# Exchanging which engine asks for which load in a 16-channel 2048 x 2048 mixing kernel

### What does this kernel compute?

```python
# x: (1, 16, 2048, 2048) float32; weights: 15 x (16, 16); bias: 15
def _conv(X, weights, bias):
    Y = None
    for i, blocks in enumerate(PARTITIONS):      # the 15 partitions of {in0, in1, out0, out1}
        Yi = einsum(...)                         # X, its transpose, its row, column, diagonal and
        Y = Yi if Y is None else Y + Yi          # total means, its diagonal; each with a 16x16 mix
    return Y + sum(bias)
def _gn(v, G=8, eps=1e-5): ...                   # normalise each group of two channels over its plane
x = x + _conv(_gn(x), weights, bias)
```

### What does the change do?

The sync engine now waits for the mix of each odd unit and then asks for the four loads of the piece that this frees. ScalarE asks for strips instead, four channels at a time and each time after an evacuation: channels 0 to 11 of the block after next behind units 5, 6 and 7, and channels 12 to 15 behind unit 0 of the next block. Sizes, addresses and buffers are the same. The two last blocks need no strips of a later block beyond those.

```diff
@@ -49,6 +49,8 @@
 PAIR_BLOCKS = BLOCKS - DIAG_BLOCKS
 FREE = 2
 LEAD = 4
+STRIPS_NEXT = {5: range(0, 4), 6: range(4, 8), 7: range(8, 12)}
+STRIPS_LATE = range(12, 16)
 PIECE_DMAS = Q * 16
 PIECE_STORES = C * 16
 ALL_DIRECT = BLOCKS * PIECES // 2 * PIECE_STORES
@@ -255,6 +257,10 @@
             eng.dma_start(piece_side(mixed_flat, LOWER, kk, rr),
                           direct_dram(x, at_block, kk, rr)).then_inc(direct_loaded[kk % 2], 16)
 
+        def load_strips(eng, at_block, par, cs):
+            for c in cs:
+                eng.dma_start(channel_side(UPPER, par, c), channel_dram(x, at_block, c)).then_inc(turned_loaded[par], 16)
+
         block = ctx.enter_context(nc.Block())
 
 
@@ -288,32 +294,40 @@
                     tile_free(c, g)
                     load_tile(c, g)
 
-            def load_strips(at_block, par):
-                for c in range(C):
-                    sp.dma_start(channel_side(UPPER, par, c), channel_dram(x, at_block, c)).then_inc(turned_loaded[par], 16)
-
             first = block_of(0, False)
-            load_strips(first, 0)
+            load_strips(sp, first, 0, range(C))
             sp.wait_ge(sums_kept, ROUNDS)
             for kk in range(2):
                 for rr in range(Q):
                     load_rows(sp, first, kk, rr)
             sp.wait_ge(tables_summed, 1)
             sp.wait_ge(along_ready, 4)
-            load_strips(block_of(1, False), 1)
-
-            def strips_after(p, par, diag=False):
-
-                then = place(sp, p + 2, diag)
-                sp.wait_ge(turned_ready, p * UNITS + UNITS)
-                load_strips(then, par)
+            load_strips(sp, block_of(1, False), 1, range(C))
+
+            def block_rows(p, diag=False, next_diag=False, last=False):
+                here = place(sp, p, diag)
+                following = None if last else place(sp, p + 1, next_diag)
+                piece_mixed = [p * UNITS + (2 * kk + 2) for kk in range(PIECES)]
+                if not isinstance(p, int):
+                    piece_mixed = [sp.snap(sp.to_reg(n)) for n in piece_mixed]
+                for kk in range(PIECES // 2 if last else PIECES):
+                    sp.wait_ge(mixed, piece_mixed[kk])
+                    for rr in range(Q):
+                        if kk < PIECES // 2:
+                            load_rows(sp, here, kk + 2, rr)
+                        else:
+                            load_rows(sp, following, kk - 2, rr)
 
             with sp.Fori(0, PAIR_BLOCKS // 2 - 1) as i:
-                strips_after(i * 2, 0)
-                strips_after(i * 2 + 1, 1)
-            with sp.Fori(PAIR_BLOCKS // 2 - 1, BLOCKS // 2 - 1) as i:
-                strips_after(i * 2, 0, True)
-                strips_after(i * 2 + 1, 1, True)
+                block_rows(i * 2)
+                block_rows(i * 2 + 1)
+            block_rows(PAIR_BLOCKS - 2)
+            block_rows(PAIR_BLOCKS - 1, next_diag=True)
+            with sp.Fori(PAIR_BLOCKS // 2, BLOCKS // 2 - 1) as i:
+                block_rows(i * 2, True, True)
+                block_rows(i * 2 + 1, True, True)
+            block_rows(BLOCKS - 2, True, True)
+            block_rows(BLOCKS - 1, True, last=True)
 
 
         @block.gpsimd
@@ -420,18 +434,13 @@
             act.wait_ge(setup_done, 1)
             bias_slices(0, 0, False)
 
-            def evacuate_block(p, par, diag=False, next_diag=False, last=False):
-                here = place(act, p, diag)
-                following = None if last else place(act, p + 1, next_diag)
+            def evacuate_block(p, par, next_diag=False, then_diag=False, left=3, first=False):
+                last = left == 1
+                following = place(act, p + 1, next_diag) if left > 1 else None
+                then = place(act, p + 2, then_diag) if left > 2 else None
                 act.wait_ge(bias_ready, p * 2 + 2)
                 for k in range(UNITS):
                     act.wait_ge(mixed, p * UNITS + (k + 1))
-                    if k % 2 == 1 and (k < 4 or not last):
-                        for rr in range(Q):
-                            if k < 4:
-                                load_rows(act, here, k // 2 + 2, rr)
-                            else:
-                                load_rows(act, following, k // 2 - 2, rr)
                     if k == 1 and isinstance(p, int) and p < 2:
                         act.wait_ge(along_ready, 2 if p == 0 else 4)
                     if k == 1 and not last:
@@ -447,19 +456,25 @@
                         one = nc.scalar.activation(result[:, lo:lo + B], banks[:, m, :], ACT.Identity,
                                                    bias=per_row_now[:, par, k * M_UNIT + m:k * M_UNIT + m + 1])
                     one.then_inc(evacuated, 1)
-
-            evacuate_block(0, 0)
+                    if k == 0 and not first and left > 1:
+                        load_strips(act, following, 1 - par, STRIPS_LATE)
+                    elif k >= min(STRIPS_NEXT) and left > 2:
+                        if k == min(STRIPS_NEXT):
+                            act.wait_ge(turned_ready, p * UNITS + UNITS)
+                        load_strips(act, then, par, STRIPS_NEXT[k])
+
+            evacuate_block(0, 0, first=True)
             evacuate_block(1, 1)
             with act.Fori(1, PAIR_BLOCKS // 2 - 1) as i:
                 evacuate_block(i * 2, 0)
                 evacuate_block(i * 2 + 1, 1)
-            evacuate_block(PAIR_BLOCKS - 2, 0)
-            evacuate_block(PAIR_BLOCKS - 1, 1, next_diag=True)
+            evacuate_block(PAIR_BLOCKS - 2, 0, then_diag=True)
+            evacuate_block(PAIR_BLOCKS - 1, 1, next_diag=True, then_diag=True)
             with act.Fori(PAIR_BLOCKS // 2, BLOCKS // 2 - 1) as i:
                 evacuate_block(i * 2, 0, True, True)
                 evacuate_block(i * 2 + 1, 1, True, True)
-            evacuate_block(BLOCKS - 2, 0, True, True)
-            evacuate_block(BLOCKS - 1, 1, True, last=True)
+            evacuate_block(BLOCKS - 2, 0, True, left=2)
+            evacuate_block(BLOCKS - 1, 1, left=1)
 
 
         @block.tensor
```

### What does the profiler show before the change?

How to read it: one execution, slowest core, us unless ns; L and a number is a source line. 1 busy time by engine, 2 the same in 40 slices (tenths; PEclk the granted TensorE clock), 3 DMA queues, 4 the chain that set the end, 5 groups by cost and what they waited for, 6 DMA issues and landing times. The chain is left out here.

```text
span 3115.8 us, 31519 instructions
## 1 busy us (share of the span) xinstructions
PE 2015.6 (65%) x5594; PEld 691.5 (22%) x5594; DVE 2399.9 (77%) x2102; ACT 1294.0 (42%) x2840; POOL 1699.0 (55%) x2756
## 2 busy tenths in 40 slices
PE   6667666766666656766666666667666765666664
PEld 0000000022222222222222222222222222222222
DVE  7777777768988888888789889888988993454442
ACT  4666666643333333333333333333333333333333
POOL 0000000006767776777677778777677785566566
PEclk7666666668888888888788888888888887887887
DMA  9999999979989999999999999999999999888886
GB/s 404 421 422 421 421 422 421 421 181 247 256 227 256 258 241 255 239 254 248 237 245 254 265 235 259 256 261 267 246 246 247 271 276 224 185 182 181 199 168 97
DMA packets 571707, 842.79 MB, mean 270 GB/s; under 512 B 178190, under 2 KB 473102, under 8 KB 538766
## 3 DMA queue, kind: packets, MB, share of 16 engines
q1 hardware_dynamic: 195856, 421.88, 38.7%
q0 software_dynamic: 220160, 270.38, 35.7%
q10 hardware_dynamic: 155518, 148.97, 20.0%
HBM read 570.75 MB, written 268.44 MB: 269 GB/s over the span
## 5 line engine op out<-in xcount | busy, mean ns | idle before, releaser
L326 POOL DMA_DIRECT2D out<-result x2304 | 1435.2, 623 | 1272.3 <-ACT result L447 851.4
L527 PE MATMUL psum<-mixed_in,mix 128*128 128x512 f32 x2304 | 1323.0, 728 | 831.8 <-ACT result L447 634.5
L447 ACT ACTIVATE result<-psum,per_row_now 128x256 f32<-128x256 f32 x2304 | 869.3, 488 | 1336.3 <-issue 891.5
L619 DVE STREAM_TRANSPOSE mixed_in<-turned 64x2048 f32<-64x2048 f32 x288 | 1057.5, 3672 | 30.3 <-PE psum L533 23.2
L718 DVE STREAM_TRANSPOSE turned<-result 64x2048 f32<-64x2048 f32 x224 | 824.0, 3679 | 215.0 <-ACT result L447 115.8
L527 PEld LDWEIGHTS psum<-mixed_in,mix 128*128 128x128 f32 x2304 | 519.2, 235 | 1526.5 <-issue 1352.8
L474 PE MATMUL psum<-turned,result 128*32 128x512 f32 x2048 | 426.0, 921 | 216.2 <-DMA turned<-in_x 216.2
L574 DVE BATCH_NORM_STATS2 result<-turned 128x6 f32<-128x512 f32 x640 | 394.7, 679 | 0.0
L330 POOL DMA_DIRECT2D out<-turned x448 | 263.7, 589 | 137.0 <-issue 119.8
L533 PE MATMUL psum<-along_now,spread 96*128 96x512 bf16 x1152 | 297.0, 379 | 8.5 <-ACT along_now L418 8.5
L385 ACT ACTIVATE mixed_in<-turned 128x2048 bf16<-128x2048 f32 x96 | 183.4, 1910 | 230.5 <-DMA turned<-in_x 230.4
(11 more groups left out here) (94 smaller groups left out, 112.3 us busy)
## 6 DMA issues: line engine op xcount, KB each, us to landing
turned<-in_x SPq DMA_DIRECT2D x256, 1024.0 KB, 14.3
turned<-in_x SPq DMA_DIRECT2D x576, 256.0 KB, 11.6
out<-result POOLq DMA_DIRECT2D x2304, 64.0 KB, 6.4
mixed_in<-in_x ACTq DMA_DIRECT2D x568, 256.0 KB, 9.4
out<-turned POOLq DMA_DIRECT2D x448, 256.0 KB, 7.9
mixed_in<-in_x SPq DMA_DIRECT2D x8, 256.0 KB, 10.1
result<-in_weights ACTq DMA_DIRECT2D x31, 1.0 KB, 5.8
result<-in_consts SPq DMA_DIRECT2D x1, 290.5 KB, 5.2
```

Source lines behind the costliest of these rows:

```text
L326: pool.dma_start(rows, slot.rearrange("p (m s) -> p m s", s=B)).then_inc(direct_stored[kk % 2], 16)
L447: one = nc.scalar.activation(result[:, lo:lo + B], banks[:, m, :], ACT.Identity, bias=per_row_now[:, par, k * M_UNIT + m:k * M_UNIT + m + 1])
L527: nc.tensor.matmul(banks[j], mix[:, :], mixed_flat[:, lo:lo + BANK], start=True, stop=False, skip_group_check=True)
L619: v.transpose(unit_side(mixed_flat, UPPER, k), unit_strips(UPPER, par, k)).then_inc(turned_ready, 1)
```

### What were the times without the change?

| | before |
|---|---|
| time, median of 3 | 3090.88 us |
| time of the profiled execution / its span | 3117.47 us / 3115.8 us |
| busy: VectorE, TensorE, GpSimd, ScalarE | 77%, 65%, 55%, 42% |
| DMA share of the sync queue, over the span (stage one and strips) | 38.7% |
| DMA share of GpSimd's queue (all stores) | 35.7% |
| DMA share of ScalarE's queue (direct rows) | 20.0% |
| from issue to landing, median: strips / direct rows | 11.6 us / 9.4 us |
| from issue to landing, median: 64 KB store / 256 KB store | 6.4 us / 7.9 us |

### What was predicted before the run?

It took the ring of two result slots to bound diagonal blocks and 97% busy DMA engines to bound pair blocks; 32 us (diagonal) and 18 us (pairs) off 3091 gave about 3040 us, 8 times in 10 between 2965 and 3110 us.

### What happened to the run time?

Faster: a run takes 5.0% less time than it did.

The changed kernel took 2931.36 us (median of 4 runs, 2927.53 to 2944.65) against 3078.5 us (median of 4 runs, 3064.34 to 3113.62; one run more than above) for the kernel before. The ratio is 0.950, with a 95% interval of 0.945 to 0.954: 147 us, or 5%, faster. The profiled executions took 2944.65 us and 3117.47 us; the one of before was 39 us slower than this median, so the traces differ by 173 us where the medians differ by 147 us.

What follows compares the result with a forecast made beforehand.

Steps and rivals of the forecast that it cites:

- the 6.9 us of requests: ScalarE's four load requests between mix and evacuation of every odd unit; removing them saves 7 us a block at best.
- the chain "evacuate, store, reuse the slot": Ring of two result slots, thought to limit diagonal blocks: 29 us a slot, 58 us of a block's 64 us.
- the term for the pair blocks: Pair blocks: shorter waits for rows and stores, at most 3% of some 1830 us, counted as 1%, 18 us.
- still have it inside: Requests return behind units 5, 6, 7 and 0, so two of four pieces keep the 6.9 us; two lose it.
- the strongest objection: Four requesting units in a row cost ScalarE 10 us each; up to 2 us on each of 28 pair blocks, 3150 us.
- The diagonal blocks: Eight diagonal blocks save 4 us each, 32 us, partly including 20 fewer ScalarE requests in the last two blocks.
- a side effect: In pair blocks, waits for rows (138 us) and for stores (255 us) could shrink.
- The rival that spreading the strips brought the gain: Experiments' theory, not the prediction's: the burst of 16 strips costs; spreading alone gives 2930 to 2990 us; no chance given.

### Why was the prediction wrong, and where it was right?

The change made the kernel 147 us faster (3078.5 to 2931.4 us, ratio 0.950). The main cause is where ScalarE's DMA requests stand, not which engine asks for what: four requests, 6 to 7 us, no longer sit between a unit's mix and its evacuation. With only that moved and the engines not exchanged the kernel took 2902.6 us against 3088.8 us (median of 13 further runs of the kernel before). With the engines exchanged but the requests put back ahead of the evacuation it took 3086.7 us; in that kernel a wait for VectorE had moved ahead of one evacuation a block as well, so it shows the direction and not a price.

- **The direction and the mechanism were forecast.** The prediction took the 6.9 us of requests out of the chain "evacuate, store, reuse the slot" and forecast a gain, 3040 us. It held a change within 2% the likeliest outcome (0.47, against 0.40 for faster), and its range, 2965 to 3110 us, did not hold the 2931 us.
- **The step that failed is the term for the pair blocks: 18 us forecast, 122 us measured** (in two traces that differ by 173 us where the medians differ by 147 us). The prediction capped it, saying that "with the DMA engines 97% busy the most is 3% of some 1830 us", and counted 1%. The time per block in fact fell from 67.7 to 63.2 us, 6.7%, while the DMA share went only from 0.97 to 0.98 and the rate rose from 249 to 268 GB/s. With the requests behind and the engines not exchanged it reached 271 GB/s, also at 0.98. The share was not a ceiling on the rate. The largest wait among the rows read before, 580 us in 1600 us in which ScalarE's evacuations stood behind "issue", had no term for the pair blocks; it fell from 362 to 138 us per 1000 us. VectorE, at 87%, had more room, and by busy time it is now, at 94%, the nearest limit: 16 transposes of 3.7 us are 59 us of the 63 us.
- **Second, the prediction let the requests come back in full.** It reckoned that behind units 5, 6, 7 and 0 two of the four pieces "still have it inside", 6.9 us each. But requests placed behind the eight activations of a unit go out while these run: with the requests moved and the engines not exchanged, the first was issued a median of 0.7 us ahead of the start of the evacuation that precedes it in the program. Holding these requests until the evacuation had ended cost 128 us (2902.6 to 3030.6 us). The same overlap answers the strongest objection, four units in a row at 10 us each, 3150 us: the 3 us of evacuation and the 7 us of requests do not add up, and a pair block took 63.2 us, not 69. A part did come back: the 138 us per 1000 us that are left.
- **The diagonal blocks were closer.** Forecast 4 us for each of 8 blocks, 32 us; measured 65.6 to 57.1 us a block, 42 us over five of them, and 16 us more in the tail behind, where requests fall away. The term came to 32 us where 58 us were measured.
- **What the prediction took for a side effect went another way.** It said that waits for rows and for stores "could shrink". Waits for stores grew, from 159 to 352 us per 1000 us: once ScalarE is ready earlier, the landing of the stores is what it waits for. Waits for rows shrank a little, from 86 to 73 us per 1000 us, but they have no slack. In the changed kernel rows are asked for when the mix has freed their slot; with that request held until the odd unit was evacuated, the kernel took 3045.0 us, 114 us more, and TensorE's waits for rows rose from 102 to 451 us in the same 1400 us. So there are two rings: result slots (mix, evacuate, store, land) and row slots (mix, ask, land). The reading that fits the runs, though no run shows it by itself, is that requests ahead of the evacuation hold up the first, requests behind its end the second and the next unit's evacuation, and requests beside it hold up either one less. They are not free: with the requests beside the evacuation and the engines not exchanged, the fastest kernel, TensorE waited 382 us for rows in 1400 us, against 123 us in the kernel before.
- **The rival that spreading the strips brought the gain fell.** Spread alone, with everything else as before, the kernel took 3140.2 us against 3088.8 us.

What stays open: why spreading strips costs 51 us in the kernel before and nothing measurable (2908.5 against 2902.6 us) once the requests stand behind the evacuation; and which part of the exchange makes the change some 29 us slower than the move alone (the intervals of the two ratios, 0.945 to 0.954 and 0.934 to 0.946, overlap a little). In 1400 us ScalarE waited 193 us behind requests in the change and 24 us with the move alone, which would fit the four requesting units in a row. The Trainium skill, "DMA: Bandwidth & Descriptors", section "Issuing engines are not separate DMA queues", says that issuing from several engines saves only the time that the sequencer needs to initiate a DMA. The runs agree in that the exchange of the issuing engines brought no gain: 2931.4 us with it and 2902.6 us without, the requests behind the evacuation in both cases. The page calls that time usually small; here, at about 1.5 us a request against 9.4 us to landing and four in a row, its place decided the result.

### What carries over to other kernels?

When an engine both computes and asks for DMAs, look at what its requests stand ahead of in program order: put them behind an instruction whose result someone waits for, close enough that they are issued while it runs. Moving them to another engine is a second question, and here it brought nothing beyond what the place in the program gave. When requests are moved, look also at what waits move with them. Before capping a gain by a DMA share near 1, look for idle time on the engines in the same stretch that is put down to "issue" or to another engine; if it is there, the ring of waits may be the limit and not the bytes.

### What did the runs show of the hardware that was not expected?

- At nearly the same DMA share, 0.97, 0.98 and 0.98, and with the same transfers, the rate was 249, 268 and 271 GB/s in three kernels that differ in the place of their requests and, for the second, in the engine that asks. Why the same packets took longer in the slower kernel no run shows.
- A DMA request of 256 KB issued by ScalarE takes about 1.5 us of its instruction stream (medians of 1.3 to 1.6 us in the kernels tried). The eight activations of the unit ahead of it in the program need not have begun when it goes out (with the requests behind the evacuation, first request at 1645.54 us, these activations from 1646.62 us), while activations behind it start only when it is done (in the kernel before, last request to 1655.60 us, next work at 1655.74 us). In that kernel the lead over them was never more than 1.3 us in 142 cases.
